# Edge counts of a graph kernel: lane marks made in batches, source marks in one operation with a ring of four, zero rows stored in another stage

## The diff under test

Lane marks are no longer made block by block. One VectorE comparison makes those of 16 blocks, from a 16-bit copy of the lane labels, and all 176 blocks stay in SBUF. The source marks of a block come from one comparison over all 1250 columns into a ring of four buffers instead of two. The matmuls are the same in number and size, but take both operands at addresses computed from the loop counter. The table is loaded in two halves. The buffer of zeros, its memset (now on VectorE) and the 19 stores of zero rows move from the sort to the count.

```diff
--- before.py
+++ after.py
@@ -172,7 +172,6 @@
             one_row = sb("one_row", [P, EC], F32, c)
             tot = sb("tot", [P, 4, T], F32, c)
             fill = sb("fill", [S, SC, RW], F32, c)
-            blank = sb("blank", [128, 2, D], F32, c)
             row = sb("row", [L, 2, 2, G * L], F16, c)
             keys16 = sb("keys16", [128, 2, 2 * L], F16, c)
             ohjT = sb("ohjT", [P, 2, G, L], F32, c)
@@ -187,7 +186,6 @@
             ohjT_made, looked, taken = sem("ohjT_made"), sem("looked_up"), sem("lookup_taken")
             null_made, null_put, ready = sem("null_made"), sem("null_put"), sem("pos_ready")
             keys_made, keys_put = sem("keys_made"), sem("keys_put")
-            blank_made, blank_put = sem("blank_made"), sem("blank_put")
             labelled = sem("nodes_labelled")
             put, lanes_turned, act_step = dma_sem("record_put"), sem("dst_turned"), sem("act_step")
             off_made, ohl_made, counted_in = sem("off_made"), sem("ohl_made"), sem("degrees_counted")
@@ -219,17 +217,7 @@
                         for h in range(2):
                             sp.wait_ge(row_free, b * 2 + (h + 1))
                             sp.dma_start(row[:, h], v[:, bass.ds(b * 2 + h, 1), :].rearrange("k a n -> k (a n)").partition_broadcast(L)).then_inc(row_ld[h], 16)
-                    sp.wait_ge(blank_made, 1)
-                    v = x_slots.rearrange("(n u p) d -> n p u d", u=2, p=128)
-                    for n in range(SLOT_TILES // 2):
-                        sp.dma_start(v[n], blank[:]).then_inc(blank_put, 16)
-
-                    v = y_slots.rearrange("(n u p) d -> n p u d", u=2, p=128)
-                    reached = 2 * N // 256
-                    for n in range(reached, SLOT_TILES // 2):
-                        sp.dma_start(v[n], blank[:]).then_inc(blank_put, 16)
                     loads(sp)
-                    sp.wait_ge(blank_put, 16 * (SLOT_TILES - reached))
 
                 @block.gpsimd
                 def _(pool):
@@ -237,7 +225,6 @@
                     pool.wait_ge(null_made, 1)
                     nc.gpsimd.memset(fill[:, :, RW - 1:RW], -1.0)
                     nc.gpsimd.memset(fill[:, :, 0:1], -1.0).then_inc(null_made, 1)
-                    nc.gpsimd.memset(blank[:], 0.0).then_inc(blank_made, 1)
                     pool.wait_ge(null_put, 16)
                     pool.wait_ge(ld_attr, 32)
                     scatter_records(pool, rec, pos_i, range(FULL + 1), put, ready)
@@ -469,41 +456,51 @@
 
         def count_matrix(Asb, edge_pairs):
 
+            B = 16
             recs = sb("recs", [S, SC, RW], F32, c)
-            w = sb("w", [S, 2, P], F16, c)
-            hot = sb("hot", [S, 2, N], F16, c)
+            w = sb("w", [S, SC, P], F16, c)
+            lane16 = sb("lane16", [S, SC], F16, c)
+            hot = sb("hot", [S, 4, N], F16, c)
             iota16 = sb("iota16", [S, N], F16, c)
             zero = sb("zero", [S, 512], F16, c)
-            C0 = COLS[0][1]
-            ld, zeroed, w_made, hot_made, stored = (sem(n) for n in ("recs_loaded", "zeroed", "first_columns_made", "last_columns_made", "A_stored"))
-            first_used = [sem(f"first_columns_used{h}") for h in range(2)]
-            used = [sem(f"marks_used{h}") for h in range(2)]
+            blank = sb("blank", [128, 2, D], F32, c)
+            ld, zeroed, ranked, copied, w_made, stored = (sem(n) for n in ("recs_loaded", "zeroed", "iota_copied", "lanes_copied", "lane_marks_made", "A_stored"))
+            hot_made, used = sem("source_marks_made"), sem("source_marks_used")
             tile_done, tile_kept = sem("tile_done"), sem("tile_kept")
+            blank_made, blank_put = sem("blank_made"), sem("blank_put")
             with nc.Block() as block:
                 @block.sync
                 def _(sp):
-                    sp.dma_start(recs[:], table.rearrange("(p c) w -> p c w", p=S)).then_inc(ld, 16)
+                    for rows_ in (slice(0, 64), slice(64, S)):
+                        sp.dma_start(recs[rows_], table.rearrange("(p c) w -> p c w", p=S)[rows_]).then_inc(ld, 16)
+                    sp.wait_ge(blank_made, 1)
+                    blanks = [x_slots.rearrange("(n u p) d -> n p u d", u=2, p=128)[n] for n in range(SLOT_TILES // 2)]
+                    blanks += [y_slots.rearrange("(n u p) d -> n p u d", u=2, p=128)[n] for n in range(2 * N // 256, SLOT_TILES // 2)]
+                    for n, rows_ in enumerate(blanks):
+                        sp.dma_start(rows_, blank[:]).then_inc(blank_put, 16)
                     for t in range(T):
                         sp.wait_ge(tile_kept, t + 1)
                         sp.dma_start(A_dram[:, t, :], Asb[:, t, :]).then_inc(stored, 16)
+                    sp.wait_ge(blank_put, 16 * len(blanks))
                     sp.wait_ge(stored, 16 * T)
+
 
                 @block.vector
                 def _(dve):
                     nc.vector.memset(zero[:], 0.0).then_inc(zeroed, 1)
-                    nc.vector.tensor_copy(iota16[:], iota[:]).then_inc(zeroed, 1)
-                    dve.wait_ge(zeroed, 2)
-                    dve.wait_ge(ld, 16)
+                    nc.vector.memset(blank[:], 0.0).then_inc(blank_made, 1)
+                    nc.vector.tensor_copy(iota16[:], iota[:]).then_inc(ranked, 1)
+                    dve.wait_ge(ranked, 1)
+                    dve.wait_ge(ld, 32)
+                    nc.vector.tensor_copy(lane16[:], recs[:, :, 0:1].rearrange("p c a -> p (c a)")).then_inc(copied, 1)
+                    dve.wait_ge(copied, 1)
                     for n in range(SC):
-                        h = n % 2
-                        dst = recs[:, n, 1:2]
-                        if n >= 2:
-                            dve.wait_ge(first_used[h], n // 2)
-                        nc.vector.tensor_scalar(hot[:, h, 0:C0], iota16[:, 0:C0], dst, None, ALU.is_equal)
-                        if n >= 2:
-                            dve.wait_ge(used[h], n // 2)
-                        nc.vector.tensor_scalar(w[:, h], iota16[:, 0:P], recs[:, n, 0:1], None, ALU.is_equal).then_inc(w_made, 1)
-                        nc.vector.tensor_scalar(hot[:, h, C0:N], iota16[:, C0:N], dst, None, ALU.is_equal).then_inc(hot_made, 1)
+                        if n % B == 0:
+                            nc.vector.tensor_tensor(w[:, n:n + B], iota16[:, 0:P].unsqueeze(1).to_broadcast([S, B, P]),
+                                                    lane16[:, n:n + B].unsqueeze(2).to_broadcast([S, B, P]), ALU.is_equal).then_inc(w_made, B // 2)
+                        if n >= 4:
+                            dve.wait_ge(used, n - 3)
+                        nc.vector.tensor_scalar(hot[:, n % 4], iota16[:], recs[:, n, 1:2], None, ALU.is_equal).then_inc(hot_made, 1)
 
                 @block.tensor
                 def _(pe):
@@ -514,14 +511,13 @@
                         for j, (c0, cn) in enumerate(COLS):
                             nc.tensor.matmul(bank[0:P, 3 * (t % 2) + j, 0:cn], zero[:, 0:P], zero[:, 0:cn], start=True, stop=False, skip_group_check=True)
                         with pe.Fori(edge_pairs[t], edge_pairs[t + 1]) as n:
+                            pe.wait_ge(w_made, n + 1)
                             for h in range(2):
+                                pe.wait_ge(hot_made, n * 2 + (h + 1))
                                 for j, (c0, cn) in enumerate(COLS):
-                                    if j < 2:
-                                        pe.wait_ge((w_made, hot_made)[j], n * 2 + (h + 1))
-                                    last = nc.tensor.matmul(bank[0:P, 3 * (t % 2) + j, 0:cn], w[:, h], hot[:, h, c0:c0 + cn], start=False, stop=False, skip_group_check=True)
-                                    if j == 0:
-                                        last.then_inc(first_used[h], 1)
-                                last.then_inc(used[h], 1)
+                                    last = nc.tensor.matmul(bank[0:P, 3 * (t % 2) + j, 0:cn], w[:, bass.ds(n * 2 + h, 1), :].rearrange("p a n -> p (a n)"),
+                                                            hot[:, bass.ds(n % 2 * 2 + h, 1), c0:c0 + cn].rearrange("p a n -> p (a n)"), start=False, stop=False, skip_group_check=True)
+                                last.then_inc(used, 1)
 
                         nc.tensor.matmul(bank[0:P, 7, 0:2], zero[:, 0:P], zero[:, 0:2], start=True, stop=True).then_inc(tile_done, 1)
```

## The computation

```python
# x: (1250, 512); src, dst: (20000,)
neigh = jax.ops.segment_sum(feature[src], dst, num_segments=n)      # L2_gnn
agg = jax.ops.segment_sum(x[s], d, num_segments=n)                  # L3_gnn
# L0_gnn: the same with loops added and weights dinv[src] * dinv[dst]
out = jax.ops.segment_sum(h[src2] * norm[:, None], dst2, num_segments=n)
```

## The kernel as it stood

| | |
|---|---|
| median of 3 runs | 2664.58 us (2661.97 to 2672.82) |
| the profiled execution | 2659.63 us, span 2657.8 us |
| busy: TensorE / VectorE / ScalarE / GpSimd | 2038.6 / 1468.3 / 722.8 / 787.9 us |
| last scatter of the sort issued | 272.19 us |
| table load of the count issued | 278.24 us |
| first comparison of the count | 283.08 us |
| last count matmul | 416.5 us |

### Profiler output for the unedited kernel

One profiled execution on the slowest core, in us unless ns is written; L12 is line 12 of the kernel. 1 busy time (PEld: TensorE's weight loads), 2 busy tenths in 40 slices (PEclk: granted clock), 3 DMA queues, 4 the chain that ended last, 5 costly groups with the idle time before them and its releaser, 6 DMA issues. The chain is left out here.

```text
span 2657.8 us, 29102 instructions
## 1 busy us (share of the span) xinstructions
PE 2038.6 (77%) x8245; PEld 1098.6 (41%) x8245; DVE 1468.3 (55%) x3256; ACT 722.8 (27%) x2596; POOL 787.9 (30%) x675
## 2 busy tenths in 40 slices
PE   4652798669397774898889999987791995699575
PEld 4652346347252221333344544543361452445243
DVE  8881794512568887887534768674415116501622
ACT  4431010123147785222110433342120100200031
POOL 1776000030325775577100526355001000000011
PEclk9997899889699997899999999998896997799787
DMA  6352110273535776677320000000366100100254
GB/s 92 81 155 73 44 49 18 98 226 111 179 98 163 221 214 155 192 210 210 82 64 4 5 1 1 1 1 0 113 204 154 39 0 22 36 0 0 98 167 145
DMA packets 141607, 247.44 MB, mean 93 GB/s; under 512 B 50621, under 2 KB 68895, under 8 KB 140234
## 3 DMA queue, kind: packets, MB, share of 16 engines
q0 software_dynamic: 51104, 113.76, 15.8%
q1 hardware_dynamic: 80158, 117.17, 14.6%
q10 hardware_dynamic: 10230, 15.14, 1.7%
HBM read 193.92 MB, written 52.01 MB: 93 GB/s over the span
## 5 line engine op out<-in xcount | busy, mean ns | idle before, releaser
L940 POOL DMA_INDIRECT x_slots<-xn,pos_i x40 | 47.5, 1186 | 876.9 <-ACT xn L1006 519.1
L539 PE MATMUL bank<-iota,ones 128*128 128x512 f32 (+1 forms) x250 | 116.7, 600 | 204.6 <-DVE stats L564 111.2
L1623 PE MATMUL bank<-pv,w 128*125 128x512 f32 x352 | 186.2, 645 | 15.4 <-DVE pv L1653 15.3
L1978 DVE TENSOR_REDUCE mxp<-bank 125x1 f32<-125x500 f32 (+1 forms) x240 | 123.6, 582 | 122.6 <-PE bank L1847 122.5
L1959 POOL TENSOR_TENSOR psum_k<-psum_k,pT 125x1250 f32<-125x1250 f32 x64 | 170.8, 2697 | 58.4 <-ACT pT L1941 58.4
L136 POOL DMA_INDIRECT edge_table<-rec,pos_i x157 | 153.8, 979 | 111.6 <-DVE pos_i L441 56.9
L1448 PE MATMUL bank<-q,wT 125*128 x528 | 143.2, 387 | 54.3 <-DVE prod L1462 40.4
L1429 ACT ACTIVATE prod<-prod 128x64 f32<-128x64 f32 x704 | 171.0, 244 | 41.7 <-DVE prod L1462 40.6
L1604 POOL DMA_INDIRECT vg<-v_rows,idx x160 | 151.2, 945 | 66.3 <-issue 45.7
L2068 PE MATMUL bank<-A,xn 125*128 125x500 f32 (+1 forms) x480 | 168.3, 512 | 1.4 <-PEq L552 1.4
L2103 DVE TENSOR_TENSOR tmp<-bank,bs 125x512 f32<-125x512 f32 x20 | 13.8, 692 | 277.8 <-PE bank L2078 277.8
(11 more groups left out here) (457 smaller groups left out, 3898.9 us busy)
## 6 DMA issues: line engine op xcount, KB each, us to landing
xs<-x_slots SPq DMA_DIRECT2D x32, 512.0 KB, 8.1
y_slots<-xs SPq DMA_DIRECT2D x51, 256.0 KB, 2.1
row<-edge_keys SPq DMA_DIRECT2D x20, 512.0 KB, 5.2
x_slots<-blank SPq DMA_DIRECT2D x14, 512.0 KB, 9.3
b2b<-in_L_ffn_b_dram SPq DMA_DIRECT2D x3, 2048.0 KB, 10.0
count_matrix<-A SPq DMA_DIRECT2D x10, 610.4 KB
A<-count_matrix SPq DMA_DIRECT2D x5, 1093.8 KB
w1s<-in_L_ffn_W_dram SPq DMA_DIRECT2D x8, 512.0 KB, 10.4
```

Of the source, the lines that this page charges most:

```text
L539: nc.tensor.matmul(bank[:, 7, 0:cols], ones[:], iota[:, 0:cols], start=True, stop=True)
L1623: nc.tensor.matmul(y, w[:, h], pv[:, h], start=False, stop=False, skip_group_check=True).then_inc(used[h], 1)
L1978: nc.vector.tensor_reduce(mxp[:, h, t, j:j + 1], bank[0:P, bank_of("s", m, t, j, h), 0:cn], X, ALU.max).then_inc(reduced, 1)
```

## Forecast, written ahead of the run

VectorE was taken to bound the count stage, with TensorE close behind at about 101 us: 132 us falls to 105, 27 us less, minus 2 us for stalls, giving 2639 us for the kernel, range 2629 to 2653.

## Timing with the edit

Slower: a run takes 0.57% more time than it did.

The changed kernel takes 2681.96 us in the median of 6 runs (2680.38 to 2683.89), against 2666.82 us for the kernel before (6 runs, 2661.97 to 2672.82). The ratio is 1.0057, with a 95% interval of 1.0043 to 1.0070: 15 us slower, where 26 us faster was forecast.

The account below looks back on a forecast made before the run.

Parts of the forecast that it names:

- TensorE's time per block: Count stage: 0.52 us a block at the full clock, with zero matmuls about 101 us, close behind VectorE's 105 us.
- The way to the other side: Count matmuls: if register addresses need several operations of 46 ns each, sequencer at 0.8 us a block, kernel at 2675 us.
- VectorE's prices: Count stage: about 0.46 us per comparison over 1250 columns, 2.24 us per lane-mark batch, 0.60 us a block in all.
- the 2 us for stalls: Count stage: 2 us taken off the gain for stalls where VectorE's batches and TensorE collide despite the ring of four.
- 105 plus 2: Count stage after the change: VectorE's 105 us at 0.60 us a block, plus 2 us for stalls.
- the prediction's 132: Count stage before the change: VectorE's 0.75 us a block over 176 blocks, 132 us.
- the forecast gain: Count stage: VectorE's work 27 us less, with 2 us taken off for stalls.
- The zero stores' move: From sort to count: gives nothing, since GpSimd's scatters set the sort's end; in the count the stores lie under comparisons.
- VectorE's sum: Count stage: VectorE's 105 us in all, said to include the first batch, which with the lane copy delays TensorE's first matmul.

## Looking back

### Why the prediction was wrong

- **The step that failed: TensorE's time per block.** The prediction gave TensorE 0.52 us a block, "close behind" VectorE, by halving the 1.04 us that a block takes at half the clock. In the changed kernel a block takes 0.87 us, because TensorE's sequencer, and not its array, sets the pace. The matmuls take both addresses from the loop counter, which puts eight register operations into each pair of blocks, 13 in all where there had been four. Main cause of the outcome: with constant addresses and all else as changed, the stage from first to last count matmul fell from 153.7 to 112.9 us; with register addresses (and the ring of four that they index) put alone into the kernel before, it rose from 132.9 to 145.1 us and the kernel became slower by a ratio of 1.0058, where the change has 1.0057.
- **Why halving misled.** The 1.04 us is the array's time, and it hides the sequencer's. The kernel before has it with constant addresses, and the changed kernel with register addresses: from 284 to 289 us, at a granted clock of 0.50, TensorE is busy throughout (row below), and the comparisons that wait for it start 1.04 us apart (285.17, 286.21, 287.25 us). From 300 us on, at a granted clock of 1.00, the array needs less than the sequencer's 0.87 us, and only there does the sequencer set the pace.

```profile
284.00:289.00 5.00, 5.00 (x15) 3.15 (x16) 3.05 (x6) 0.00 (x0) 0.00 (x0) 0.50 1.05 406
```

- **The way to the other side was named, but held for improbable.** The prediction allowed 2675 us if the sequencer needed 0.8 us a block, at 3%; 0.87 us and 2681.96 us were measured. Beside it stood the 46 ns that the profile shows for a register operation, by which 13 of them would be 0.3 us a block (an estimate), well under 0.52. In the changed kernel such operations begin about 0.1 us apart: four of them and the loop's branch make up 0.73 us without a weight load at a turn of the loop. The Trainium skill, "Perfetto Trace Analysis", section "Per-engine timelines", says that of an instruction of the sequencer alone the profiler reports only the execution, not the decoding and semaphore wait before it or the pushing of its update after it. By that the price has to be read from the distance between starts, and the trace agrees (mostly 41 to 48 ns shown, about 0.1 us apart).
- **The sequencer has no lead to hide it.** The same section of the Trainium skill shows a matmul's semaphore wait in a queue behind the sequencer, which meanwhile goes on, while a sequencer-only instruction waits in the sequencer itself. Before, the profile put the waits for marks on the weight loads. In the changed kernel they are, as far as the trace tells, on the register operations: the first address operation starts at 283.5 us, when the first comparison ends (282.95 plus 0.55), and the profile calls the weight load's 9.4 us before it "issue"; with constant addresses it puts 9.2 us there on the comparison. That fits the idle time at each turn, but no run moved the waits alone, so their share is not shown.
- **VectorE's prices were right, the 2 us for stalls was not.** The forecast was 0.46 us for one comparison over 1250 columns and 2.24 us for a batch of lane marks. In the changed kernel four comparisons ran from 282.95 us for 1.90 us, so about 0.45 us apart, and a batch took 2.234 us. But with constant addresses, where the wait for issue is gone, it took 116.1 us from VectorE's first operation on the table (279.96) to the last count matmul (396.07), against a forecast of 105 plus 2 (in the kernel before, the same distance was 133.5 us against the prediction's 132). After a batch TensorE stands for 1.14 us, and then VectorE has to follow TensorE at 0.53 us a block. So some 8 us of the forecast gain were not there even with a free sequencer. What was left of it lay on an engine that no longer set the pace: VectorE idled 10 of 40 us in the changed kernel.
- **The zero stores' move was not nothing.** The prediction held that the scatters alone set the end of the sort. With the stores in the sort, one gap between two scatters was 9.2 us, without them 4.2 us, so the count's table load was issued 5.0 us earlier. With the stores put back the gap was 9.9 us. SyncE's loads of weights had queued behind the stores, and their share in the gap wasn't separated. This gain hid some of the loss.
- **The load in two halves was left out.** It took 7.13 us to VectorE's first operation instead of 4.84, and 7.04 us with the zero stores put back into the sort. The lane copy and first batch, which the prediction had counted in VectorE's sum, put TensorE's first matmul 2.9 us further back. These 5.2 us used up the 5.0 us from the scatters, which leaves the 20.8 us of the slower pairs.

### What to carry to other kernels

Before an operand's address is made to depend on a loop counter, count the register operations that it puts between the matmuls, and price them by the distance between their starts, not by their length. When two engines seem to wait for each other, look at when the awaited buffer was really made; if long before, the wait is the sequencer's own, and it shows here as "issue" (82.7 us in the stage) with both engines below full. A block's time at the lower clock can't simply be halved for the higher one: here 1.04 us became 0.87 us and not 0.52, as the sequencer took over. Work taken off the engine that sets the pace is worth only what the next one leaves, here TensorE's sequencer and not its array.

### What the hardware showed that was not expected

- A register operation on TensorE's sequencer is mostly shown with 41 to 48 ns, and at the turn of the loop they begin about 0.1 us apart (344.7, 344.8, 344.9 and 345.0 us); the loop's branch shows 215 ns.
- GpSimd's 157 scatters pause once, at about 209 us, at the same scatter in all five kernels: 4.2 us without SyncE's 10 MB of stores in the sort, 9.2 to 9.9 us with them (and with the weight loads behind them). Most other scatters begin 1.26 us apart in either case. What the pause itself comes from is open.
- A load of 968 KB took about 2 us longer to its first use as two halves of 64 partitions (7.04 to 7.18 us) than whole (4.84 to 5.34 us).
